# Segment softmax in the third layer of a graph network: one maximum per segment and group, 0/1 gates in the running sums

## The chip, the cores and the metric

One NeuronCore of a Trainium2 chip runs the whole program in one launch. The metric is the device time in microseconds (us), the median of 3 runs; smaller is better.

## The reference, cut to what matters

The program is four graph layers over 50,000 nodes and 25,000 edges, 128 features, in float32. The edges come sorted by their target `dst`. The third layer (`_L2_gnn_ref`) is the one that the change touches. For each edge it forms an attention weight for each of 8 heads and sums messages over all edges that end at the same node (a segment):

```python
att = jnp.sum(qe * k_rel, axis=-1) * pri_e / SQRT_DK              # (E, 8)
seg_max = jax.ops.segment_max(att, edge_dst, num_segments=n)
att_exp = jnp.exp(att - seg_max[edge_dst])
denom = jax.ops.segment_sum(att_exp, edge_dst, num_segments=n)
alpha = att_exp / (denom[edge_dst] + 1e-16)
aggr = jax.ops.segment_sum(alpha[:, :, None] * msg, edge_dst, num_segments=n)
h_new = _typed_proj(jax.nn.gelu(aggr, approximate=False), W_upd, b_upd, node_type)
out = h_new + x       # then a layer norm, a gain and a shift chosen by the node's type
```

Any value may stand in for `seg_max` as long as all edges of a segment share it, since it cancels in `alpha`. The other layers, with the norms between them, take the other two thirds of the time, and the change leaves their work alone.

## The kernel before

Edges are taken in 49 groups of `G` = 512 (`NGE` = 49), columns of tiles with the 128 features, or the 8 heads, on the partitions. The five stages follow one another (`first_done`, `second_done`, `third_done` separate them): layer 1, a sort with the node part of layer 2, layer 2, layer 3 (the profile's 1705 to 3024 us), layer 4. The eight PSUM banks are one tensor `bank`; most SBUF buffers are views into one tensor `arena`, so the trace calls nearly all of them `arena`.

Every engine runs its own list of steps. `sweep(n, parts)` writes the list out: a part `(1, place, step)` puts `step(g)` at the place `g + place`, and all are issued in order of place, so the decimals in the tables fix the order of the work on each engine by hand. Steps wait for one another with counting semaphores (`need(engine, E2[name], g)` waits until `name` has been signalled for group g, `landed` until a transfer has arrived). A number such as 1.46 is thus a place in the order, about in units of one group's time.

In the third layer one group passes through these steps (engine in brackets):

- GpSimd (POOL in the profile) gathers source and target rows (`gather_src2`, `gather_dst2`, four indirect DMAs each, L536) into rings `hs2` (4 buffers) and `hd2` (5 buffers); `gather_dst2(g)` waits for `var3` of g - 5, which `l2_sum` signals at the end of its statistics (L643) when it has done with `hd2`. `scatter_x3` writes finished rows to `x3` and `out` (eight indirect DMAs, L542) after `row`.
- SyncE loads the edge types and one-hot rows (`load_types`), the gates (`load_gate2`) and the rows `x2e` (`load_x2e`).
- TensorE turns the rows (`turn_s`, `turn_d`, L1345), forms key, value and query (`typed`, L1505 and L1506; three weight matrices by node type), applies the relation matrices (`relate_k`, `relate_v`, L1510), sums over the heads' features into the scores (`l2_att`, L1558), spreads weights of 8 heads over 128 partitions (`spread_a`, L1563; `spread_c`, L1568), turns the denominators (`l2_dent`, L1575; `l2_rden`, L1583), and computes gain and shift rows (`l2_affine`, L1362) and the update (`l2_update`, L1602, L1603).
- VectorE (DVE) masks by type (`masks`, L906, two passes each), multiplies query and key (`l2_prod`, L934), and does the softmax: `l2_max` scans a running maximum `mx` that restarts at each segment (L944; the gate `restart` adds -1e30 at the first edge of a segment), then forms two rows of exponents `ein`: score minus running maximum (L946), and the step of the running maximum from edge to edge plus the gate (L947, L949). ScalarE takes the exponential of both rows in one instruction, 8 x 1024 (`l2_exp`, through `copy`, L1135). The second row `eo[:, 1]` is the factor by which every sum so far is rescaled. `l2_den` scans the denominator with it (L956). `spread_c` brings it to 128 partitions, and `l2_agg` scans the messages with it (L976).
- Then come `l2_divide` (L983), the exact gelu on ScalarE, `l2_update`, `l2_sum` with the statistics (L994, L639, L643), `l2_shift3` (L653, L654), `l2_norm3` on ScalarE (L1126) and `l2_rows` (L1005 to L1007). `l2_rows(g)` waits for the rows `x2e` and, because `row2` has two buffers, until the scatter of group g - 2 has landed.

Of the kernel before, what the change touches and what calls it, by code (L numbers as in the profile page):

```python
# [5 lines left out]
F32 = mybir.dt.float32  # L6
I32 = mybir.dt.int32
BF16 = mybir.dt.bfloat16
# [3 lines left out]
P = 128  # L12
D = 128
T = 4
G = P * T
H = 8
# [100 lines left out]
def gnn(nc, NP, EP, a, w, scratch, out):  # L117
# [8 lines left out]
    with ctx:  # L126
# [109 lines left out]
        gateh = view([H, 3, 2, G])  # L236
        sT = view([P, K, G]); dT = view([P, K, G])
        km = view([P, K, G]); vm = view([P, K, G]); qT = view([P, G]); prod = view([P, G])
        mx = view([H, 2, G + 1]); ein = view([H, 2, G]); eo = view([H, 2, G]); den = view([H, 2, G])
# [47 lines left out]
        gate_2, type_in, x3_scat = keys_in.again(NGE, 1), ring("type_in", 3, 4), rec_scat.again(NGE, 2 * T)  # L287
# [70 lines left out]
        def _(sp):  # L358
# [5 lines left out]
            sp.dma_start(gates.rearrange("k (p n) -> p k n", p=EG), gatew[:]).then_inc(prep["gout"].sem, 16)  # L364
            sp.wait_ge(prep["gout"].sem, 16)
# [111 lines left out]
            def load_gate2(g):  # L477
                need(sp, E2["den"], g - 3)
                need(sp, E2["ein"], g - 3)
                sp.dma_start(gateh[:, g % 3], gates[:, g * G:(g + 1) * G].partition_broadcast(H)).then_inc(gate_2.sem(g), 16)  # L480
# [16 lines left out]
            sweep(NGE, [(1, 0, load_types), (1, 0.961, load_gate2), (1, 1.356, load_x2e)])  # L497
# [14 lines left out]
        def _(pool):  # L512
# [98 lines left out]
            sweep(NGE, [(1, 0, gather_src2), (1, 0.394, gather_dst2), (1, 7.42, scatter_x3)])  # L611
# [21 lines left out]
        def _(dve):  # L633
# [302 lines left out]
            def l2_max(g):  # L936
                b = g % 2
                restart = gateh[:, g % 3, 1, :]
# [33 lines left out]
            def l2_agg(g):  # L972
# [3 lines left out]
                nc.vector.tensor_tensor_scan(out=agg2[:, b, :], data0=bank[:, 1, :], data1=vA[:],  # L976
                                             initial=agg2[:, 1 - b, G - 1:G], op0=ALU.mult, op1=ALU.add).then_inc(E2["agg"].sem, 1)
# [22 lines left out]
            def l2_rows(g):  # L1000
# [13 lines left out]
            sweep(NGE, [(1, 0, l2_mask_src), (1, 0.516, l2_mask_dst), (1, 0.725, l2_mask_k), (1, 0.751, l2_mask_v),  # L1014
                        (1, 0.981, l2_prod), (1, 1.077, l2_max), (1, 1.198, l2_den), (1, 1.322, l2_rden),
                        (1, 1.496, l2_va), (1, 1.655, l2_agg), (1, 1.672, l2_divide), (1, 1.954, l2_mask_upd),
                        (1, 2.131, l2_sum), (1, 2.815, l2_shift3), (1, 3.049, l2_rows)])
# [100 lines left out]
        def _(act):  # L1118
# [164 lines left out]
            def l2_copy_v(g):  # L1283
# [3 lines left out]
            sweep(NGE, [(1, 0, l2_copy_s), (1, 0.254, l2_copy_k), (1, 0.461, l2_copy_d), (1, 0.855, l2_copy_v),  # L1287
                        (1, 0.964, l2_query), (1, 1.085, l2_exp), (1, 1.554, l2_weights), (1, 1.66, l2_spread_rden),
                        (1, 1.861, l2_gelu), (1, 2.09, l2_gain), (1, 2.75, l2_std3), (1, 3.048, l2_norm3)])
# [52 lines left out]
        def _(pe):  # L1342
# [217 lines left out]
            def spread_a(g):  # L1560
                need(pe, E2["eo"], g)
                need(pe, E2["cs"], min(g + 1, NGE - 1))
                nc.tensor.matmul(bank[:, 0, :], headT[:], eo[:, 0, :], start=True, stop=True).then_inc(E2["a"].sem, 1)  # L1563
# [25 lines left out]
            def l2_affine(g):  # L1589
                need(pe, E2["cv"], min(g + 1, NGE - 1))  # L1590
                need(pe, E2["qc"], min(g + 1, NGE - 1))
                landed(pe, type_in, g)
# [12 lines left out]
            sweep(NGE, [(1, 0, turn_s), (1, 0.33, l2_key), (1, 0.344, turn_d), (1, 0.663, l2_value),  # L1605
                        (1, 0.804, l2_query), (1, 0.882, relate_k), (1, 1.174, l2_att), (1, 1.312, relate_v),
                        (1, 1.46, spread_a), (1, 1.535, l2_dent), (1, 1.731, spread_c), (1, 1.763, l2_rden),
                        (1, 2.052, l2_affine), (1, 2.27, l2_update)])
# [90 lines left out]
```

## Time and profile before

| | |
|---|---|
| median of 3 runs | 3830.41 us (3830.4 to 3836.46) |
| the profiled execution's own time | 3833.68 us |
| its span, first to last instruction | 3831.9 us |
| mean granted TensorE clock | 0.83 of full |
| busy share over the span: PE, DVE, POOL, ACT | 79%, 74%, 69%, 53% |
| third layer, 1705 to 3024 us: PE, DVE, POOL, ACT busy | 1259, 907, 852, 602 us |

The busy shares are means over stages with different limits. A matmul's record runs past the point at which the next one starts, so the time that a matmul takes of its engine is read from start to start. A float32 matmul stands in the trace as two records (two passes). `issue` as a releaser stands for a wait for nothing that the profile shows.

### The profile page before, as it was taken

The page shows a single profiled execution, that of the slowest core. Times are in us where ns is not written, and L with a number is a line of the kernel's source. Part 1 is how long each engine was busy: PE and PEld are TensorE (multiplying, and loading weights), DVE is VectorE, ACT ScalarE, POOL GpSimd, SP SyncE. Part 2 cuts the span into 40 slices and gives each one's busy share as a digit, 9 for nine tenths or more (in the row PEclk, how much of TensorE's full clock was granted, in tenths as well). Part 3 has the DMA queues.
Part 4 walks back from the last instruction along what each step waited for, and adds up shares of the span by engine and source line. Part 5 has one row for each costly group of instructions (what it writes and reads, how often), then busy time and mean ns, then how long its engine had stood idle before and what let it go on. Part 6 is the DMA issues. An engine that isn't in the chain of part 4 may idle for free. (4 is left out here: it accounts for less than half of the span.)

```text
span 3831.9 us, 54284 instructions
## 1 busy us (share of the span) xinstructions
PE 3046.0 (79%) x12508; PEld 1723.8 (45%) x12508; DVE 2844.7 (74%) x10374; ACT 2041.1 (53%) x4310; POOL 2645.9 (69%) x2573
## 2 busy tenths in 40 slices
PE   6888888666758888869999999999999465555654
PEld 4666664222224555534444444444454243333432
DVE  8899998788877999976777677667777465555554
ACT  4677776454435555544444444444444365555553
POOL 7666664777777777765666666666665577777775
PEclk8899998667658999979999999999999666666566
DMA  5777775777777999972222222222222122222221
GB/s 188 235 243 244 245 245 200 223 236 236 231 238 243 323 328 336 340 271 71 58 74 78 68 81 81 71 82 75 81 84 67 36 48 47 48 48 48 47 47 34
DMA packets 407541, 572.70 MB, mean 149 GB/s; under 512 B 155859, under 2 KB 163623, under 8 KB 407223
## 3 DMA queue, kind: packets, MB, share of 16 engines
q1 hardware_dynamic: 325687, 432.74, 35.0%
q0 software_dynamic: 81536, 136.49, 12.6%
q8 instruction: 106, 1.74, 0.2%
q14 instruction: 212, 1.74, 0.1%
HBM read 327.51 MB, written 259.65 MB: 153 GB/s over the span
## 5 line engine op out<-in xcount | busy, mean ns | idle before, releaser
L536 POOL DMA_INDIRECT arena<-mem_h,idx x588 | 627.0, 1066 | 387.0 <-DVE n_out_mv L643 203.0
L1135 ACT ACTIVATE arena<-bank 128x512 f32<-128x512 f32 (+3 forms) x686 | 380.9, 574 | 503.8 <-PE bank L1434 187.4
L536 POOL DMA_INDIRECT arena<-in_xt,idx x392 | 398.9, 1018 | 192.0 <-issue 116.0
L542 POOL DMA_INDIRECT mem_h<-arena,sidx x392 | 398.2, 1016 | 181.2 <-issue 150.2
L1345 PE MATMUL bank<-ident,arena 128*128 128x128 f32 x1764 | 323.4, 314 | 250.9 <-ACT arena L1300 201.8
L536 POOL DMA_INDIRECT arena<-mem_x,arena x392 | 393.4, 1004 | 124.8 <-issue 122.7
L1345 PEld LDWEIGHTS bank<-ident,arena 128*128 128x128 f32 x1764 | 237.4, 160 | 413.0 <-ACT arena L1300 234.9
L1355 PE MATMUL bank<-W,arena 128*128 128x128 f32 x1960 | 401.1, 317 | 0.0
L906 DVE SCALAR_TENSOR_TENSOR arena<-arena 128x512 f32<-128x512 f32 (+1 forms) x490 | 311.5, 686 | 42.2 <-ACT arena L1135 42.2
L1355 PEld LDWEIGHTS bank<-W,arena 128*128 128x128 f32 x1960 | 312.6, 217 | 51.1 <-issue 50.4
L1135 ACT ACTIVATE arena<-arena 8x1024 f32<-8x1024 f32 x147 | 113.6, 773 | 413.9 <-DVE arena L949 297.8
L542 POOL DMA_INDIRECT mem_x<-arena,sidx x196 | 204.4, 1043 | 97.2 <-issue 58.9
L542 POOL DMA_INDIRECT out_x<-arena,sidx x196 | 219.3, 1119 | 59.7 <-issue 59.7
L1434 PE MATMUL bank<-arena 128*128 128x392 f32 x392 | 251.9, 789 | 9.4 <-DVE arena L804 7.0
L542 POOL DMA_INDIRECT out_x<-arena x196 | 207.2, 1057 | 72.9 <-issue 59.2
L1355 PE MATMUL bank<-Wr,arena 128*128 128x128 f32 x1176 | 249.0, 297 | 0.0
L573 POOL DMA_INDIRECT mem_rec<-arena x196 | 192.8, 984 | 59.8 <-issue 57.0
L1126 ACT ACTIVATE arena<-arena,n_edge_nb,n_edge_rs 128x128 f32<-128x128 f32 x392 | 160.9, 482 | 98.7 <-DVE n_edge_nb L654 96.7
L1355 PEld LDWEIGHTS bank<-Wr,arena 128*128 128x128 f32 x1176 | 199.1, 212 | 0.0
L1626 PE MATMUL bank<-arena,wtx 128*128 128x512 f32 x98 | 100.2, 1126 | 116.8 <-ACT arena L1305 116.0
L1026 DVE BATCH_NORM_STATS2 arena<-arena 128x6 f32<-128x128 f32 x392 | 83.7, 272 | 144.2 <-DMA arena<-mem_x,arena 143.9
L1602 PE MATMUL bank<-Wu,arena 128*128 128x128 f32 x1176 | 185.5, 295 | 2.8 <-DVE arena L906 2.8
(240 smaller groups left out, 7281.8 us busy)
## 6 DMA issues: line engine op xcount, KB each, us to landing
mem_h<-arena SPq DMA_DIRECT2D x196, 256.0 KB, 5.5
arena<-mem_x2n SPq DMA_DIRECT2D x196, 256.0 KB, 5.0
arena<-in_x SPq DMA_DIRECT2D x98, 256.0 KB
arena<-mem_gates SPq DMA_DIRECT2D x98, 256.0 KB, 5.2
mem_x2n<-arena SPq DMA_DIRECT2D x98, 256.0 KB
arena<-mem_h1e SPq DMA_DIRECT2D x98, 256.0 KB, 5.4
mem_h2n<-arena SPq DMA_DIRECT2D x98, 256.0 KB
arena<-mem_h2n SPq DMA_DIRECT2D x98, 256.0 KB
```

Of the source, the lines that this page charges most:

```text
L536: pool.indirect_dma_start(out=dst[:, t, :], out_offset=None, in_=table, in_offset=bass.IndirectOffsetOnAxis(ap=index[:, t:t + 1], axis=0), ...
L542: pool.indirect_dma_start(out=table, out_offset=bass.IndirectOffsetOnAxis(ap=index[:, t:t + 1], axis=0), in_=src[:, t, :], in_offset=None, ...
L573: pool.indirect_dma_start(out=rec, out_offset=bass.IndirectOffsetOnAxis(ap=posi[:, t:t + 1], axis=0), in_=ends[:, t, :], in_offset=None).t ...
L906: last = nc.vector.scalar_tensor_tensor(out=dst_[:, k, :], in0=types_, scalar=float(k), in1=src, op0=ALU.is_equal, op1=ALU.mult)
L1026: last = nc.vector.bn_stats(out=st[:, t, :], in_=src[:, t, :])
L1126: last = nc.scalar.activation(dst[t], src[t], func, bias=N.nb[:, k % 2, t:t + 1], scale=N.rs[:, k % 2, t:t + 1])
L1135: nc.scalar.activation(dst, src, func, **kw).then_inc(done.sem, 1)
L1345: last = nc.tensor.transpose(dst[:, t * P:(t + 1) * P], src[:, t, :], ident[:])
L1355: last = nc.tensor.matmul(dst[:, c], colsT[:, c], W[:], start=(bias is None and n == 0), stop=n == len(terms) - 1 and (bias is None or t = ...
L1434: last = nc.tensor.matmul(bank[:, 6 + b, 0:NHI], OLT[:, q % 2, b], sofar[:, q % 2, :], start=True, stop=True)
L1602: nc.tensor.matmul(bank[:, 6, c], gm[:, k, c], Wu[:, k, :], start=(k == 0), stop=False)
L1626: nc.tensor.matmul(bank[:, 2, :], wtx[:], hdT3[:, b, :], start=True, stop=False)
```

## The change

It computes the maximum otherwise. A first scan runs forward as before. A second one runs **backward** over its result (steps of -1) and carries each segment's last running maximum back to the segment's first edge in the group, so `mb` has one value for all edges of a segment within the group. Scores are exponentiated minus `mb`. Within a group the sums need no rescaling any more: their gates are 0 or 1 (`gate2`, loaded from memory on all 128 partitions). Only the value that a group takes over from the one before is rescaled, by one factor per head in column `G` of `eo`, through `den_in` and `agg_in`. The second exponent row goes, `spread_c` spreads one column in place of 512, and SyncE loads one more 256 KB tile per group. `gates` in memory gets one column more, with two transfers of 4 bytes at the start.

```diff
@@ load_gate2 (SyncE)
-                sp.dma_start(gateh[:, g % 3], gates[:, g * G:(g + 1) * G].partition_broadcast(H)).then_inc(gate_2.sem(g), 16)
+                sp.dma_start(gateh[:, g % 3], gates[1, g * G:(g + 1) * G + 1].partition_broadcast(H)).then_inc(gate_2.sem(g), 16)
+                need(sp, E2["agg"], g - 3)
+                sp.dma_start(gate2[:, g % 3], gates[0, g * G:(g + 1) * G].partition_broadcast(P)).then_inc(gate_2.sem(g), 16)
-            sweep(NGE, [(1, 0, load_types), (1, 0.961, load_gate2), (1, 1.356, load_x2e)])
+            sweep(NGE, [(1, 0, load_gate2), (1, 0.552, load_types), (1, 4.513, load_x2e)])
@@ GpSimd
-            sweep(NGE, [(1, 0, gather_src2), (1, 0.394, gather_dst2), (1, 7.42, scatter_x3)])
+            sweep(NGE, [(1, 0, gather_src2), (1, 0.571, gather_dst2), (1, 4.095, scatter_x3)])
@@ l2_max (VectorE)
-                own.step(nc.vector.tensor_copy(mx[:, b, 0:1], mx[:, 1 - b, G:G + 1]))
-                own.step(nc.vector.tensor_tensor_scan(out=mx[:, b, 1:G + 1], data0=restart, data1=att,
-                                                      initial=mx[:, b, 0:1], op0=ALU.add, op1=ALU.max))
-                nc.vector.tensor_tensor(out=ein[:, 0, :], in0=att, in1=mx[:, b, 1:G + 1], op=ALU.subtract)
-                own.step(nc.vector.tensor_tensor(out=ein[:, 1, :], in0=mx[:, b, 0:G], in1=mx[:, b, 1:G + 1],
-                                                 op=ALU.subtract))
-                nc.vector.tensor_tensor(out=ein[:, 1, :], in0=ein[:, 1, :], in1=restart, op=ALU.add).then_inc(E2["ein"].sem, 1)
+                own.step(nc.vector.tensor_tensor_scan(out=mx[:, b], data0=restart, data1=att,
+                                                      initial=mx[:, 1 - b, G - 1:G], op0=ALU.add, op1=ALU.max))
+                own.step(nc.vector.tensor_tensor_scan(out=mb[:, ::-1], data0=behind, data1=mx[:, b, ::-1],
+                                                      initial=NEVER, op0=ALU.add, op1=ALU.max))
+                nc.vector.scalar_tensor_tensor(out=ein[:, G:G + 1], in0=mx[:, 1 - b, G - 1:G], scalar=restart[:, 0:1],
+                                               in1=mb[:, 0:1], op0=ALU.add, op1=ALU.subtract)
+                nc.vector.tensor_tensor(out=ein[:, 0:G], in0=att, in1=mb[:], op=ALU.subtract).then_inc(E2["ein"].sem, 1)
@@ l2_den, l2_agg (VectorE)
-                nc.vector.tensor_tensor_scan(out=den[:, b, :], data0=eo[:, 1, :], data1=eo[:, 0, :],
-                                             initial=den[:, 1 - b, G - 1:G], op0=ALU.mult, op1=ALU.add).then_inc(E2["den"].sem, 1)
+                own.step(nc.vector.tensor_tensor(out=den_in[:], in0=den[:, 1 - b, G - 1:G], in1=eo[:, G:G + 1], op=ALU.mult))
+                nc.vector.tensor_tensor_scan(out=den[:, b, :], data0=gate2[0:H, g % 3], data1=eo[:, 0:G],
+                                             initial=den_in[:], op0=ALU.mult, op1=ALU.add).then_inc(E2["den"].sem, 1)
-                nc.vector.tensor_tensor_scan(out=agg2[:, b, :], data0=bank[:, 1, :], data1=vA[:],
-                                             initial=agg2[:, 1 - b, G - 1:G], op0=ALU.mult, op1=ALU.add).then_inc(E2["agg"].sem, 1)
+                own.step(nc.vector.tensor_tensor(out=agg_in[:], in0=agg2[:, 1 - b, G - 1:G], in1=bank[:, 1, 0:1], op=ALU.mult))
+                nc.vector.tensor_tensor_scan(out=agg2[:, b, :], data0=gate2[:, g % 3], data1=vA[:],
+                                             initial=agg_in[:], op0=ALU.mult, op1=ALU.add).then_inc(E2["agg"].sem, 1)
@@ spread_c (TensorE); l2_affine also waits for the gain copy of g - 1
-                nc.tensor.matmul(bank[:, 1, :], headT[:], eo[:, 1, :], start=True, stop=True).then_inc(E2["c"].sem, 1)
+                nc.tensor.matmul(bank[:, 1, 0:1], headT[:], eo[:, G:G + 1], start=True, stop=True).then_inc(E2["c"].sem, 1)
```

The order tables of all five engines have other numbers. What they move is shown at three places. All three are from the middle or the start of the third layer.

TensorE, one group in the steady part, before: from the spread weights of group g - 1 (128x512 through `headT`, L1563) to the next such row. L1575 is `l2_dent`, L1568 `spread_c`, L1583 `l2_rden`.

```order
L1563 MATMUL bank<-arena,headT 128x512
L1575 MATMUL bank<-ident,arena 128x8 x4
L1505 MATMUL bank<-arena,Wv 128x512 x3
L1506 MATMUL bank<-arena,tparts 128x512
L1568 MATMUL bank<-arena,headT 128x512
L1583 MATMUL bank<-ident,arena 128x128 x4
L1505 MATMUL bank<-arena,Wq 128x512 x3
L1506 MATMUL bank<-arena,tparts 128x512
L1510 MATMUL bank<-arena,Ra 128x512 x3
L1345 MATMUL bank<-ident,arena 128x128 x4
L1362 MATMUL bank<-tparts,arena 128x128 x8
L1558 MATMUL bank<-arena,head 8x512
```

And now (L1571 is `spread_a`, L1583 `l2_dent`, L1576 `spread_c`, L1591 `l2_rden`, L1518 the relation matrices, L1611 and L1612 the update):

```order
L1571 MATMUL bank<-arena,headT 128x512
L1513 MATMUL bank<-arena,Wv 128x512 x3
L1514 MATMUL bank<-arena,tparts 128x512
L1583 MATMUL bank<-ident,arena 128x8 x4
L1576 MATMUL bank<-arena,headT 128x1
L1513 MATMUL bank<-arena,Wq 128x512 x3
L1514 MATMUL bank<-arena,tparts 128x512
L1591 MATMUL bank<-ident,arena 128x128 x4
L1518 MATMUL bank<-arena,Ra 128x512 x3
L1353 MATMUL bank<-ident,arena 128x128 x4
L1370 MATMUL bank<-tparts,arena 128x128 x8
L1566 MATMUL bank<-arena,head 8x512
```

The value step (Wv) now stands between `spread_a` and `l2_dent`; `l2_dent` and the one-column `spread_c` stand together; and `l2_rden` comes after the query (Wq). Behind the last row Rm (`relate_v`) now comes ahead of the update, where it stood behind it.

VectorE, from the end of `l2_max` to the next product of query and key, before (L956 is `l2_den`, L962 and L964 `l2_rden`, L970 `l2_va`, L976 `l2_agg`, L906 the masks; the order prints a scan as SCALAR_TENSOR_TENSOR):

```order
L956 SCALAR_TENSOR_TENSOR arena<-arena 8x512
L962 TENSOR_SCALAR arena<-bank 128x32
L964 RECIPROCAL arena<-arena 128x32
L970 TENSOR_TENSOR arena<-bank,arena 128x512
L906 SCALAR_TENSOR_TENSOR arena<-arena 128x512 x2
L976 SCALAR_TENSOR_TENSOR arena<-bank,arena 128x512
L983 TENSOR_TENSOR arena<-bank,arena 128x512
L906 SCALAR_TENSOR_TENSOR arena<-arena 128x512 x4
L653 RECIPROCAL n_out_rs<-n_out_sd 128x4
L654 SCALAR_TENSOR_TENSOR n_out_nb<-n_out_mv,n_out_rs 128x4
L906 SCALAR_TENSOR_TENSOR arena<-arena 128x512 x2
L934 TENSOR_TENSOR arena<-bank,arena 128x512
```

And now (L977 is `l2_va`, L969 and L971 `l2_rden`, L983 and L984 `l2_agg`, L991 `l2_divide`, L911 the masks, L939 the product):

```order
L977 TENSOR_TENSOR arena<-bank,arena 128x512
L911 SCALAR_TENSOR_TENSOR arena<-arena 128x512 x4
L969 TENSOR_SCALAR arena<-bank 128x32
L971 RECIPROCAL arena<-arena 128x32
L983 TENSOR_TENSOR arena<-arena,bank 128x1
L984 SCALAR_TENSOR_TENSOR arena<-arena 128x512
L991 TENSOR_TENSOR arena<-bank,arena 128x512
L658 RECIPROCAL n_out_rs<-n_out_sd 128x4
L659 SCALAR_TENSOR_TENSOR n_out_nb<-n_out_mv,n_out_rs 128x4
L911 SCALAR_TENSOR_TENSOR arena<-arena 128x512 x2
L939 TENSOR_TENSOR arena<-bank,arena 128x512
```

Between divide and product there are now two mask passes where there were six.

GpSimd, the start of the third layer, before: gathers, then the first scatter of group 0.

```order
L536 DMA arena<-mem_h,idx 128x128 x64
L542 DMA mem_x<-arena,sidx 50176x128 x4
L542 DMA out_x<-arena,sidx 50176x128 x4
L536 DMA arena<-mem_h,idx 128x128 x8
L542 DMA mem_x<-arena,sidx 50176x128 x4
```

And now:

```order
L541 DMA arena<-mem_h,idx 128x128 x36
L547 DMA mem_x<-arena,sidx 50176x128 x4
L547 DMA out_x<-arena,sidx 50176x128 x4
L541 DMA arena<-mem_h,idx 128x128 x8
L547 DMA mem_x<-arena,sidx 50176x128 x4
```

64 gathers (sources and targets of groups 0 to 7) stood ahead of the scatter of group 0; now 36 do (sources 0 to 4, targets 0 to 3). In the steady part `scatter_x3(g)` therefore stands behind `gather_dst2(g + 7)` before, which waits for `var3` of g + 2, and behind `gather_src2(g + 4)` now, with `gather_dst2(g + 4)` after it.

## Rows read from the trace of the kernel before

**Rows 1.** Busy time in the steady part of the third layer.
```profile
core 0: us, PE busy (x) PEld busy (x) DVE busy (x) ACT busy (x) POOL busy (x), PEclk, DMA share, GB/s
1757.00:2980.00 1223.00, 1198.51 (x4449) 600.80 (x4448) 864.09 (x1684) 574.40 (x841) 787.79 (x721) 0.96 0.26 75
```

**Rows 2.** Score matmuls (`l2_att`), whole run: durations min/median/max, first and last start.
```profile
L1558 PE MATMUL bank<-arena,head x98: 592/594/597, 1734.7 to 2983.3; 128*8 128x512 f32 x98
```

**Rows 3.** Timeline of TensorE, one group without a wait: start, us, what.
```profile
2674.51 1.02 PE L1558 MATMUL bank<-arena,head 128*8 128x512 f32 x2
...
2686.77 0.95 PE L1575 MATMUL bank<-ident,arena 8*128 8x8 f32 x8
2687.64 2.84 PE L1505 MATMUL bank<-arena,Wv 128*128 128x512 f32 x6
...
2690.65 1.02 PE L1568 MATMUL bank<-arena,headT 8*128 8x512 f32 x2
2691.59 0.66 PE L1583 MATMUL bank<-ident,arena 128*128 128x128 f32 x4
2692.09 2.74 PE L1505 MATMUL bank<-arena,Wq 128*128 128x512 f32 x6
...
2695.08 2.84 PE L1510 MATMUL bank<-arena,Ra 128*128 128x512 f32 x6
...
2698.83 1.03 PE L1558 MATMUL bank<-arena,head 128*8 128x512 f32 x2
```

**Rows 4.** Timeline of POOL, one turn of its loop and the next start.
```profile
2632.53 1.12 POOL L536 DMA_INDIRECT arena<-mem_h,idx  x1 [4.08 <-DVE n_out_mv L643]
...
2647.83 0.98 POOL L542 DMA_INDIRECT out_x<-arena,sidx  x1 [0.30 <-issue]
...
2658.63 1.12 POOL L536 DMA_INDIRECT arena<-mem_h,idx  x1 [4.09 <-DVE n_out_mv L643]
```

**Rows 5.** Timeline of VectorE in the same turn.
```profile
2650.22 0.69 DVE L1005 TENSOR_TENSOR arena<-arena 128x512 f32<-128x512 f32 x1 [3.54 <-DMA out_x<-arena,sidx]
```

**Rows 6.** Waits in the steady part: us in total, times, longest.
```profile
POOL arena L536 <- DVE n_out_mv L643: 203.0, 44, 16.0
DVE arena L976 <- PE bank L1568: 125.5, 47, 4.6
DVE arena L1005 <- DMA out_x<-arena,sidx: 94.5, 35, 3.5
```

**Rows 7.** Busy time and granted clock of two short stretches.
```profile
2600.00:2607.00 7.00, 6.73 (x22) 2.87 (x20) 6.09 (x14) 3.51 (x5) 2.60 (x3) 1.00 0.62 179
2607.00:2612.00 5.00, 5.00 (x12) 2.01 (x12) 2.29 (x5) 2.21 (x3) 3.78 (x5) 0.66 0.15 39
```

**Rows 8.** Timeline of TensorE there, and the same place one group later.
```profile
2606.48 1.03 PE L1575 MATMUL bank<-ident,arena 8*128 8x8 f32 x8 [0.27 <-DVE arena L956]
2607.44 4.54 PE L1505 MATMUL bank<-arena,Wv 128*128 128x512 f32 x6
...
2633.93 2.84 PE L1505 MATMUL bank<-arena,Wv 128*128 128x512 f32 x6
```

**Rows 9.** Groups by form in the steady part: busy us, mean ns, idle before.
```profile
L536 POOL DMA_INDIRECT arena<-mem_h,idx x353 | 388.4, 1100 | 297.3 <-DVE n_out_mv L643 203.0 <-issue 94.2
L542 POOL DMA_INDIRECT out_x<-arena,sidx x184 | 207.2, 1126 | 56.1 <-issue 56.1
L542 POOL DMA_INDIRECT mem_x<-arena,sidx x184 | 192.2, 1045 | 75.9 <-issue 55.5 <-DVE arena L1007 20.5
L944 DVE TENSOR_TENSOR_SCAN arena<-arena,bank 8x512 f32<-8x512 f32 x47 | 59.6, 1268 | 1.7
L949 DVE TENSOR_TENSOR arena<-arena 8x512 f32<-8x512 f32 x47 | 32.0, 680 | 1.6
L934 DVE TENSOR_TENSOR arena<-bank,arena 128x512 f32<-128x512 f32 x46 | 31.8, 691 | 12.5 <-PE bank L1510 12.5
```

**Rows 10.** Transfers of the rows `x2e`, whole run.
```profile
DMA to landing us min/median/max: 3.6/4.4/7.7
```

More of the change, by code:

```diff
@@ L235, in gnn @@
         tyb = view([P, 3, 2, G]); ohT = view([KK, 3, 2, G], BF16); eb = view([P, 3, G], I32)
-        gateh = view([H, 3, 2, G])
+        gateh = view([H, 3, G + 1]); gate2 = view([P, 3, G])
         sT = view([P, K, G]); dT = view([P, K, G])
         km = view([P, K, G]); vm = view([P, K, G]); qT = view([P, G]); prod = view([P, G])
-        mx = view([H, 2, G + 1]); ein = view([H, 2, G]); eo = view([H, 2, G]); den = view([H, 2, G])
+        mx = view([H, 2, G]); mb = view([H, G]); ein = view([H, G + 1]); eo = view([H, G + 1])
+        den_in = view([H, 1]); agg_in = view([P, 1]); den = view([H, 2, G])
         rr = view([P, T, H]); rb = view([P, T, H, DK])
@@ L286, in gnn @@
         src2, dst2, x2_back = src1.again(NGE, T), ring("dst2", 5, T), h1_back.again(NGE, 1)
-        gate_2, type_in, x3_scat = keys_in.again(NGE, 1), ring("type_in", 3, 4), rec_scat.again(NGE, 2 * T)
+        gate_2, type_in, x3_scat = keys_in.again(NGE, 2), ring("type_in", 3, 4), rec_scat.again(NGE, 2 * T)
         four = 16 * T
@@ L363, in _ @@
             sp.wait_ge(prep["gate"].sem, 1)
-            sp.dma_start(gates.rearrange("k (p n) -> p k n", p=EG), gatew[:]).then_inc(prep["gout"].sem, 16)
-            sp.wait_ge(prep["gout"].sem, 16)
+            sp.dma_start(gates[:, 0:EP].rearrange("k (p n) -> p k n", p=EG), gatew[:]).then_inc(prep["gout"].sem, 16)
+            for k in range(2):
+                sp.dma_start(gates[k:k + 1, EP:EP + 1], gatew[0:1, k, 0:1]).then_inc(prep["gout"].sem, 16)
+            sp.wait_ge(prep["gout"].sem, 48)
             def load_gate0(g):
@@ L937, in l2_max @@
                 b = g % 2
-                restart = gateh[:, g % 3, 1, :]
+                restart = gateh[:, g % 3, 0:G]
+                behind = gateh[:, g % 3, G:0:-1]
                 landed(dve, gate_2, g)
@@ L1013, in _ @@
             dve.wait_ge(weights, 3)
[L1014 to L1017, printed above, removed]
+            sweep(NGE, [(1, 0, l2_mask_src), (1, 0.374, l2_mask_dst), (1, 0.405, l2_mask_k), (1, 0.685, l2_mask_v),
+                        (1, 0.916, l2_prod), (1, 1.122, l2_max), (1, 1.259, l2_den), (1, 1.34, l2_va),
+                        (1, 1.496, l2_rden), (1, 1.515, l2_agg), (1, 1.612, l2_divide), (1, 2.009, l2_mask_upd),
+                        (1, 2.271, l2_sum), (1, 2.671, l2_shift3), (1, 3.212, l2_rows)])
             third_done(dve)
@@ L1286, in l2_copy_v @@
                 copy(vm[:, 0, :], bank[:, 3, :], E2["cv"])
-            sweep(NGE, [(1, 0, l2_copy_s), (1, 0.254, l2_copy_k), (1, 0.461, l2_copy_d), (1, 0.855, l2_copy_v),
-                        (1, 0.964, l2_query), (1, 1.085, l2_exp), (1, 1.554, l2_weights), (1, 1.66, l2_spread_rden),
-                        (1, 1.861, l2_gelu), (1, 2.09, l2_gain), (1, 2.75, l2_std3), (1, 3.048, l2_norm3)])
+            sweep(NGE, [(1, 0, l2_copy_s), (1, 0.421, l2_copy_d), (1, 0.473, l2_copy_k), (1, 0.694, l2_copy_v),
+                        (1, 0.883, l2_query), (1, 1.159, l2_exp), (1, 1.384, l2_weights), (1, 1.655, l2_spread_rden),
+                        (1, 1.894, l2_gelu), (1, 2.312, l2_gain), (1, 2.696, l2_std3), (1, 3.084, l2_norm3)])
             third_done(act)
@@ L1562, in spread_a @@
                 need(pe, E2["cs"], min(g + 1, NGE - 1))
-                nc.tensor.matmul(bank[:, 0, :], headT[:], eo[:, 0, :], start=True, stop=True).then_inc(E2["a"].sem, 1)
+                nc.tensor.matmul(bank[:, 0, :], headT[:], eo[:, 0:G], start=True, stop=True).then_inc(E2["a"].sem, 1)
             def spread_c(g):
@@ L1591, in l2_affine @@
                 need(pe, E2["qc"], min(g + 1, NGE - 1))
+                need(pe, E2["ubgc"], g - 1)
                 landed(pe, type_in, g)
@@ L1604, in l2_update @@
                 last.then_inc(E2["u"].sem, 1)
[L1605 to L1608, printed above, removed]
+            sweep(NGE, [(1, 0, turn_s), (1, 0.299, l2_key), (1, 0.361, turn_d), (1, 0.68, l2_value),
+                        (1, 0.748, l2_query), (1, 0.938, relate_k), (1, 1.1, l2_att), (1, 1.129, relate_v),
+                        (1, 1.51, spread_a), (1, 1.694, l2_dent), (1, 1.697, spread_c), (1, 1.814, l2_rden),
+                        (1, 2.044, l2_affine), (1, 2.195, l2_update)])
             third_done(pe)
@@ L1692 @@
               "h2n": ((NP, D), F32), "x2e": ((EP, D), F32), "x3": ((NP, D), F32), "rec": ((EP + 2, 2), I32),
-              "gates": ((2, EP), F32), "kinds": ((NF,), F32), "hot_e": ((KK, NF), BF16), "hot_n": ((KK, NP), BF16)}
+              "gates": ((2, EP + 1), F32), "kinds": ((NF,), F32), "hot_e": ((KK, NF), BF16), "hot_n": ((KK, NP), BF16)}
     scratch = {n: nc.dram_tensor("mem_" + n, shape, dt, kind="Internal").ap() for n, (shape, dt) in shapes.items()}
```

## The prediction

> **What bounds the kernel now.** I read the busy time by stretch first. In the steady part of the third layer TensorE is busy 1198.5 of 1223 us, VectorE 864, POOL 788, the DMA engines a quarter, at a mean granted clock of 0.96 [rows 1]. That looks like TensorE alone. The score matmuls give the length of a group: 49 groups of two records, the first record of the last group 0.4 us before the 2983.3 of the row, so (2982.9 - 1734.7)/48 = 26.00 us [rows 2]. But a group without a wait, at full clock, takes TensorE only 2698.83 - 2674.51 = 24.32 us [rows 3]. So 26.00 - 24.32 = 1.68 us per group are something else.
>
> The timelines of POOL and VectorE show what. POOL starts a `gather_dst2` at 2632.53, released by the statistics of `l2_sum`, issues 4 gathers and 8 scatters back to back, and ends them at 2648.81 [rows 4]. `l2_rows` on VectorE has waited 3.54 us for that scatter and starts at 2650.22 [rows 5]. Behind it stand `l2_max`, `l2_sum` and the statistics, and these release the next gather at 2658.63 [rows 4]. That is a **closed loop**: 16.28 us of POOL, 1.41 landing, 8.41 back to POOL, together 26.10. Both its waits stand in the list, 44 times 203.0 us and 35 times 94.5 us in 47 groups [rows 6]. The loop sets the pace in most groups.
>
> The second thing is the **clock**. In the stretch up to 2607 it is 1.00 (2.4 GHz), in the next 5 us 0.66, so part of them at 1.2 GHz [rows 7]. The engine had just run `spread_a` and `l2_dent`, both with 8 of 128 rows, and waited 0.27 us; the value step then takes 4.54 us where it takes 2.84 a group later [rows 8], 1.70 lost. Over the steady part 0.96 means 8% of 1223 us at half clock, half of that lost: 49 us, 1.0 us per group [rows 1]. These losses lie beside the loop, not on top of it.
>
> **The change part by part, per group.**
>
> *TensorE.* `spread_c` takes 2691.59 - 2690.65 = 0.94 us from start to start [rows 3]. With one column it is two passes that still load 8x128 weights. The nearest row is `l2_dent`, eight such passes in 2687.64 - 2686.77 = 0.87, so 0.11 each and 0.22 for two [rows 3]. The low end is nothing, the high end the present 0.94. I take 0.22: 24.32 - 0.94 + 0.22 = **23.60**, between 23.4 and 24.3.
>
> *VectorE.* The forward scan stays. The backward scan is bounded below by one plain pass over 8x512, 0.68, and above by two forward scans, 2.54; I take the forward scan's 1.27, as a step of -1 reads as many elements [rows 9]. Two 8x512 passes go, 1.36, with the one-element copy [rows 9]. Three tiny operations with their waits come, some 0.2 each by the gaps around the copy. The sum is near +0.4 on 864/47 = 18.4 [rows 1], so 18.8 of 23.6: not the bound. `l2_agg` keeps its scan.
>
> *ScalarE.* The exponential has 513 columns in place of 1024. It is busy 574 of 1223 us [rows 1]; what it saves lies beside other work.
>
> *POOL and its loop.* The scatter of g now stands ahead of the gather of g + 4, which waits for `var3` of g - 1, long signalled. `l2_rows(g + 2)` finds the scatter of g landed more than a group ago. The loop opens, and POOL needs only its own work: 8 x 1.100 + 4 x 1.126 + 4 x 1.045 = 17.5, with a gap of 0.30 behind each of 16, so **22.3** [rows 9, 4]. That is under 23.6 by 1.3. The last target gather is issued some 7 us before `turn_d` wants it.
>
> *TensorE's new waits.* The six mask passes between divide and product become two. The chain behind `l2_rden` is then divide 0.61, `l2_shift3` 0.29 and two passes 1.29 from start to start, 2.2. It must fit between the end of `l2_rden` and of Ra: 0.50 + 2.84 - 0.66 = 2.68 [rows 3]. It fits with 0.5 to spare; today the product waits 12.5/46 = 0.27 for TensorE [rows 9]. The denominator, 0.27 late in the row [rows 8], gains the whole value step as cover (3.0 us). If that were gone, `l2_dent` would wait as now. The added wait of `l2_affine` is for a gain copy of the group before and costs nothing.
>
> *Clock.* The value step, 128 rows, now separates `spread_a` from `l2_dent`. The low stretch that preceded the fall is split, and its idle time should go. I expect few falls.
>
> *SyncE.* One more 256 KB tile per group raises the traffic by about an eighth on DMA engines that are a quarter busy [rows 1]. Nothing waits for it that a load three groups ahead does not cover. The two transfers of 4 bytes at the start cost 0 to 3 us, and I take 1. Filling and draining stay: the last scatters follow the last rows as before.
>
> *Sum.* I allow 0.2 us per group of small waits over 23.6: 23.8. The third layer gains 48 x (26.00 - 23.8) = 106 us, less 1. Against the profiled execution's 3833.7 this is 3728.7; the median of the runs is 3.3 lower, so **3725**. Of the 106, the matmul gives 0.72 x 48 = 35 and the order of work the rest.
>
> **Rivals.**
>
> *The clock still falls in every group.* `l2_dent` and the one-column `spread_c` stand together, 1.1 us with almost nothing in the array, then the query. For it: the fall in the trace came behind just such work. Against: no idle time and full matmuls on both sides. Price 1.70: 23.6 + 1.7 = 25.3, gain 34 us, 3797; with a fall in every second group 24.5, gain 72, 3758. The Trainium skill ("TensorE: Matmul & The Clock Gate", What's actually happening) says that a monitor sets the clock by how busy the array has been, and by that rule taking 511 columns out speaks against this change. Chance 0.13.
>
> *POOL becomes the bound.* An indirect DMA takes POOL 0.98 at its quickest and 1.05 to 1.13 on average [rows 4, 9]; something holds it up at times, and VectorE is busy 71% there [rows 1]. The change adds a scan with both inputs in SBUF and turns `l2_agg` into one. If each holds up POOL once for its length, 22.3 + 2.5 = 24.8, gain 58, 3773. The Trainium skill ("GPSIMD Engine Reference", Specifications) names contention on the SBUF interface with VectorE operations of two SBUF inputs, which the mean of 1.10 against 0.98 fits. Against: most VectorE operations there are of this kind already. Chance 0.12.
>
> *A chain on VectorE turns out late* by 0.5 us a group, between `l2_rden` and the product or because the backward scan costs 2.5: 24.3, gain 82, 3749. This lies within the range. Chance 0.12.
>
> *Slower.* `load_x2e(g)` now stands behind `load_gate2(g + 4)`, which waits for `l2_agg(g + 1)`. `l2_rows(g)` waits for these rows, and stands ahead of `l2_den(g + 2)` and so of `l2_agg(g + 2)`: a new closed loop. Its part on VectorE is about 12 us (rows, denominator, sum, statistics, `l2_va`, four mask passes, `l2_rden`, the scan), its part on SyncE three issues, 1 us, and the landing, 4.4 at the median and 7.7 at most [rows 10]. That makes 17 to 21, below 23.6. It decides the pace from a landing of 10.6 us and makes the kernel slower from 13: with 15 us, 28 per group, +96 us, 3926. For it: bigger traffic in front of it. Against: no landing in the trace is that long. Chance 0.05, with other waits that eat the whole gain 0.04 more, near 3830.
>
> *The change does not do what it says*: the loop through `var3` stays, since POOL's list is the same turn of three steps. Then the group stays near 25.5 and only small parts come, 3806. The distance between gather and scatter speaks against it. Chance 0.04.
>
> **Numbers.** Forecast 0.50, the rivals as above. The likeliest gives 3725. The low end is a group of 23.5, 3712; the high end takes in the late chain, POOL and half of the clock's falls, 3780. Between them lie 8 in 10. A difference of 0.2%, 8 us, is about what a measurement of this kernel can tell from none. Faster 0.90, same 0.03, slower 0.07.
>
> **What would show it.** The score matmuls 23.6 to 24.0 us apart; the waits of POOL for `n_out_mv` and of `l2_rows` for `out_x` gone; a granted clock of 0.99 or more in the steady part; `spread_c` at 0.2; a backward scan of 1.27; POOL idle for 1 to 1.5 us per group. I am wrong if POOL is never idle, if the query or the value step takes 4.5 us in many groups, or if `l2_rows` waits for `mem_x2e`.

## The result, and the profile after

The changed kernel takes 3720.35 us (median of 4 runs, 3718.94 to 3723.09) against 3830.4: ratio 0.9714, 95% interval 0.9696 to 0.9732. The forecast was 3725 in a range of 3712 to 3780. The score matmuls, the busy time of the steady part, and lines of the waits answer to [rows 2], [rows 1] and [rows 6].

The source view of the score matmuls, changed kernel (durations min/median/max in ns, first and last start):

```profile
L1566 PE MATMUL bank<-arena,head x98: 593/594/596, 1729.3 to 2863.7; 128*8 128x512 f32 x98
```

Busy time by stretch, changed kernel:

```profile
core 0: us, PE busy (x) PEld busy (x) DVE busy (x) ACT busy (x) POOL busy (x), PEclk, DMA share, GB/s
1757.00:2870.00 1113.00, 1112.76 (x4455) 576.61 (x4453) 873.18 (x1738) 554.18 (x845) 851.84 (x724) 1.00 0.31 93
```

Waits in that stretch, changed kernel (us in total, times, longest):

```profile
DVE arena L991 <- PE bank L1591: 95.9, 47, 2.4
DVE arena L977 <- ACT arena L1143: 77.9, 47, 2.9
...
POOL mem_x L547 <- DVE arena L1015: 39.8, 2, 33.3
...
DVE arena L939 <- PE bank L1518: 15.8, 46, 0.3
```

A group takes (2863.3 - 1729.3)/48 = 23.63 us where it took 26.00, which is 114 us over 48 groups. This mean takes in the first interval, 19.62 us; all the others but the last are 23.71 or 23.72. The profiled spans differ by 3831.9 - 3721.4 = 110.5: 5 us less lie before the first score matmul, 9 more behind the last. Of these 9, 3 are the draining of the layer and 6 layer 4, whose work is the same; a second profile of the changed kernel (span 3714.8) has 23.63 per group too and 5 us less behind the last score matmul. So all of the gain is in the length of a group. Both waits of the loop, POOL for `n_out_mv` and `l2_rows` for `out_x`, are gone from the list, and the granted clock of the steady part is 1.00, 2.4 GHz.

TensorE, one group of the changed kernel, the part that answers to [rows 3]:

```profile
2199.46 1.02 PE L1566 MATMUL bank<-arena,head 128*8 128x512 f32 x2
...
2210.76 1.12 PE L1571 MATMUL bank<-arena,headT 8*128 8x512 f32 x2
2211.82 2.85 PE L1513 MATMUL bank<-arena,Wv 128*128 128x512 f32 x6
2214.59 0.39 PE L1514 MATMUL bank<-arena,tparts 9*128 9x512 bf16 x1
2214.82 0.95 PE L1583 MATMUL bank<-ident,arena 8*128 8x8 f32 x8
2215.63 0.36 PE L1576 MATMUL bank<-arena,headT 8*128 8x1 f32 x2
2215.92 2.85 PE L1513 MATMUL bank<-arena,Wq 128*128 128x512 f32 x6
...
2223.17 1.03 PE L1566 MATMUL bank<-arena,head 128*8 128x512 f32 x2
```

No row of the group has an idle time before it. From score matmul to score matmul it is 23.71 us; `spread_c`, start to start, is 2215.92 - 2215.63 = 0.29 where it was 0.94.

Groups by form in that stretch, changed kernel, answering to [rows 9] (busy us, mean ns, idle before):

```profile
L541 POOL DMA_INDIRECT arena<-mem_h,idx x356 | 438.6, 1232 | 108.6 <-issue 108.6
L547 POOL DMA_INDIRECT out_x<-arena,sidx x184 | 228.8, 1244 | 56.1 <-issue 56.1
L547 POOL DMA_INDIRECT mem_x<-arena,sidx x184 | 184.4, 1002 | 95.3 <-issue 55.5 <-DVE arena L1015 39.8
...
L949 DVE TENSOR_TENSOR_SCAN arena<-arena,bank 8x512 f32<-8x512 f32 x47 | 59.3, 1261 | 0.0
L951 DVE TENSOR_TENSOR_SCAN arena<-arena 8x512 f32<-8x512 f32 x47 | 57.0, 1214 | 1.6
...
L955 DVE TENSOR_TENSOR arena<-bank,arena 8x512 f32<-8x512 f32 x47 | 31.6, 672 | 0.0
```

The backward scan (L951) takes 1.21 us, a little less than the forward one. POOL is the surprise: its indirect DMAs have become longer, 8 x 1.232 + 4 x 1.244 + 4 x 1.002 + 16 x 0.30 = 23.6 us per group, and of the 39.8 us that it waits for `l2_rows`, 33.3 are one wait at the start. Two engines now look full. The experiments had to say which of them sets the time, and which part of the change gave what.

### The profile page after: what moved, and what is told of

Read it like the earlier page. It is cut to its first block and busy times, and to the rows that moved or that the text cites. A ratio compares the mean times of both kernels' runs of the same rounds, so it can differ in the third digit from the quotient of the medians.

```text
span 3721.4 us, 54432 instructions
## 1 busy us (share of the span) xinstructions
PE 2946.9 (79%) x12508; PEld 1695.7 (46%) x12508; DVE 2849.9 (77%) x10423; ACT 2019.7 (54%) x4310; POOL 2716.5 (73%) x2573
## 5 line engine op out<-in xcount | busy, mean ns | idle before, releaser
L541 POOL DMA_INDIRECT arena<-mem_h,idx x588 | 676.0, 1150 | 191.8 <-issue 180.0
L911 DVE SCALAR_TENSOR_TENSOR arena<-arena 128x512 f32<-128x512 f32 (+1 forms) x490 | 308.1, 687 | 42.1 <-ACT arena L1143 41.9
L547 POOL DMA_INDIRECT out_x<-arena,sidx x196 | 242.1, 1235 | 59.7 <-issue 59.7
L547 POOL DMA_INDIRECT mem_x<-arena,sidx x196 | 196.5, 1003 | 112.5 <-issue 58.2
L1143 ACT ACTIVATE arena<-arena 8x513 f32<-8x513 f32 x147 | 92.7, 630 | 296.7 <-DVE arena L955 152.4
L1313 ACT ACTIVATE arena<-bank 128x512 f32<-128x512 f32 x147 | 81.6, 589 | 191.5 <-PE bank L1636 191.3
```

The lines of the kernel that those rows point to most:

```text
L541: pool.indirect_dma_start(out=dst[:, t, :], out_offset=None, in_=table, in_offset=bass.IndirectOffsetOnAxis(ap=index[:, t:t + 1], axis=0), ...
L547: pool.indirect_dma_start(out=table, out_offset=bass.IndirectOffsetOnAxis(ap=index[:, t:t + 1], axis=0), in_=src[:, t, :], in_offset=None, ...
L911: last = nc.vector.scalar_tensor_tensor(out=dst_[:, k, :], in0=types_, scalar=float(k), in1=src, op0=ALU.is_equal, op1=ALU.mult)
L1143: nc.scalar.activation(dst, src, func, **kw).then_inc(done.sem, 1)
L1313: nc.scalar.activation(dst, src, func, **kw).then_inc(S[ready].sem, 1)
```

## The experiments

Theory A is that of the prediction: POOL's loop and the falling clock paced the kernel, the order of the work removes both, and TensorE is then the bound. Rivals: B, the cheaper arithmetic gives the gain; C, POOL sets the pace of the changed kernel; D, its scans hold POOL up; and two theories of why the clock no longer falls.

### Which part of the change gives the gain

Four kernels take one part each. `order_only` is the kernel before with all five new tables, `math_only` the change with all five old ones:

```diff
-            sweep(NGE, [(1, 0, gather_src2), (1, 0.394, gather_dst2), (1, 7.42, scatter_x3)])
+            sweep(NGE, [(1, 0, gather_src2), (1, 0.571, gather_dst2), (1, 4.095, scatter_x3)])
...
```

> The computation of before with the order tables of all five engines taken from the change (and the wait in l2_affine that goes with them). Theory A (POOL's loop and the clock set the pace before, the order removes both): only spread_c stays at 0.94 us, so 24.4 to 24.7 us per group, 3755 to 3765 us. Theory B (the cheaper arithmetic gives the gain): about 3830 us, and the waits of POOL for n_out_mv stay.

> The computation of the change with the order tables of before on all five engines. Theory A: the loop POOL, l2_rows, l2_max, l2_sum, POOL stays closed and is hardly shorter, so 25.6 to 26.0 us per group, 3810 to 3830 us, with both waits of the loop still in the list. Theory B: most of the 110 us, 3720 to 3760 us.

`pool_only` is the kernel before with the one line above, `math_pool` the changed kernel with that line new and the other four tables old:

> The kernel before with GpSimd's table alone from the change. Theory A: POOL's waits for n_out_mv and those of l2_rows for out_x go; TensorE keeps its order and with it part of the clock's falls behind spread_a and l2_dent, so 24.4 (no fall left) to 25.4 us per group (falls as before), 3753 to 3802 us. Theory B: 3830 us.

> The change with the tables of before on SyncE, VectorE, ScalarE and TensorE, and GpSimd's table alone from the change. Theory A (POOL's order opens the loop, and the arithmetic pays once TensorE is the bound): TensorE needs 23.7 per group, and the 8-row matmuls spread_a and l2_dent still stand together, so some falls of the clock as before: 23.8 to 24.8 us per group, 3725 to 3775 us. Theory E (the tables of the other engines are needed for the new arithmetic): above 3790 us.

Measured, with the length of a group from the first and last score matmul of each trace:

| kernel | us | ratio to before, 95% interval | us per group | granted clock |
|---|---|---|---|---|
| before | 3831 to 3835 | | 26.00 | 0.96 |
| new arithmetic alone | 3862.18 | 1.0081 (1.0064 to 1.0097) | 26.66 | 0.94 |
| POOL's table alone | 3768.72 | 0.9830 (0.9813 to 0.9846) | 24.66 | 0.98 |
| all tables, old arithmetic | 3778.29 | 0.9857 (0.9840 to 0.9873) | 24.83 | 0.98 |
| new arithmetic and POOL's table | 3729.13 | 0.9735 (0.9720 to 0.9750) | 23.83 | 1.00 |
| the whole change | 3720.35 | 0.9714 (0.9696 to 0.9732) | 23.63 | 1.00 |

POOL's line alone gives 65 us, well inside what A said. All tables with the old arithmetic take 3778 us, 13 more than the 3765 at which A's range ended: the clock still falls there, as shown below. The arithmetic alone does not gain nothing, as A had it, it **costs** 28 us. On top of POOL's line it gives 36 to 40 (by the ratios or by the length of a group), and the other four tables together 8 or 9 more; the whole change gives 110. With the old arithmetic the four other tables give nothing, and rather cost a little (24.83 against 24.66). So B is wrong, and the two parts are worth more together than apart.

Why the arithmetic alone costs time is in its loop. POOL and VectorE of `math_only`, timeline of one turn:

```profile
2618.44 1.30 POOL L541 DMA_INDIRECT arena<-mem_h,idx  x1 [3.97 <-DVE n_out_mv L648]
...
2645.66 1.30 POOL L541 DMA_INDIRECT arena<-mem_h,idx  x1 [3.97 <-DVE n_out_mv L648]
```

```profile
2637.37 0.69 DVE L1013 TENSOR_TENSOR arena<-arena 128x512 f32<-128x512 f32 x1 [3.54 <-DMA out_x<-arena,sidx]
```

The turn is 27.22 us. VectorE's part, 2645.66 - 2637.37 = 8.29, is 0.12 shorter than in [rows 5]. POOL's part with the landing, 2637.37 - 2618.44 = 18.93, is 1.24 longer than the 17.69 of [rows 4, 5]. The same twelve DMAs take longer: in this turn the second and the fourth scatter take 1.70 and 1.50 us where they took 1.00 and 0.98. The second one starts 0.40 us after `l2_agg` (L984), which now reads two SBUF inputs; over the stretch, DMAs that start during this scan take up to 1.99 us, where those that start during the old scan, with one input in PSUM (L976), take 1.02 at most. TensorE's saving cannot show, because TensorE was not what the loop waited for.

### The loop closed again

> The change with GpSimd's table of before (scatter at 7.42, behind the gather of g + 7). Theory A: the loop closes again, POOL waits for n_out_mv and l2_rows for out_x, 26 to 27 us per group, 3830 to 3880 us: all of the gain is lost. Theory B (the rest of the change carries a good part by itself): 3770 us or less.

3793.10 us (ratio 0.9884, 0.9858 to 0.9909), 25.12 per group. Waits of this kernel, 1757 to 2850:

```profile
DVE arena L1013 <- DMA out_x<-arena,sidx: 135.9, 40, 6.3
POOL arena L541 <- DVE n_out_mv L648: 134.4, 42, 12.7
```

Both waits of the loop are back, so the one line does close it, and 73 of the 110 us go. The other 37 stay (against the kernel before measured beside this run it is 41), which A had not foreseen; it had 3830 us or more. VectorE's timeline tells why:

```profile
2209.45 0.69 DVE L1013 TENSOR_TENSOR arena<-arena 128x512 f32<-128x512 f32 x1 [6.20 <-DMA out_x<-arena,sidx]
2214.59 0.38 DVE L648 BATCH_NORM_AGGREGATE n_out_mv<-n_out_st 128x2 f32<-128x6 f32 x4
```

POOL starts its next gather at 2215.81. From `l2_rows` back to POOL it is 6.36 us where it was 8.41: in the new order of VectorE `l2_max` stands ahead of `l2_rows` and no longer inside the loop; `l2_den` with its scan of 1.27 us stands there instead. The tables of the other engines shorten the loop; POOL's opens it.

### Is TensorE the bound, or POOL?

POOL's eight scatters become four. The kernel then leaves out the third layer's writes to `out`, and `l2_rows` awaits four landings in place of eight:

```diff
-                for target in (x3, out):
-                    scatter(target, sidx[:, g, :], row2[:, g % 2], x3_scat.sem(g))
+                scatter(x3, sidx[:, g, :], row2[:, g % 2], x3_scat.sem(g))
```

> The change, with the third layer's finished rows scattered into x3 alone and not into out: four indirect DMAs less per group, some 6 us of POOL's work (the output then lacks these rows' values where layer 4 does not write again). Theory A (TensorE alone bounds the changed kernel, POOL keeps up by chance): 23.6 us per group, 3715 to 3722 us, POOL idle 5 us per group. Rival C (POOL, which is never idle there, sets the pace or shares it): faster than the change by 0.5 us per group or more, below 3700 us.

3716.86 us (0.9690, 0.9669 to 0.9711), 23.63 per group as before. POOL waits 331.8 us for `l2_rows`:

```profile
POOL mem_x L547 <- DVE arena L1014: 331.8, 46, 32.0
```

A quarter of its DMAs taken from an engine that is never idle changes nothing in the length of a group (the draining is shorter, 38.5 against 44.4 us from the last score matmul to layer 4). C is wrong.

More work on VectorE, the backward scan done twice:

> The change with the backward scan done twice, 1.3 us more on VectorE per group. Theory A with room on VectorE (l2_va waits 1.7 us per group for ScalarE in the changed kernel): 3720 to 3730 us. Rival D (each scan with both inputs in SBUF holds POOL up, and POOL has no time to spare): POOL's work grows from 23.6 by about 1 us per group, +25 to +60 us, 3745 to 3780 us, with a longer mean of its indirect DMAs.

3720.28 us (0.9706, 0.9683 to 0.9729), 23.63 per group. The waits of `l2_va` for ScalarE, 77.9 us in the changed kernel, are down to 18.8 (1757 to 2850), so the second scan filled that room. POOL's means are 1.229, 1.105 and 1.146 for gathers, `x3` and `out`, which makes 23.6 us per group again. D had this at 24.6. A second backward scan does not add to POOL's time.

More work on TensorE, `spread_c` with 512 columns again:

```diff
-                nc.tensor.matmul(bank[:, 1, 0:1], headT[:], eo[:, G:G + 1], start=True, stop=True).then_inc(E2["c"].sem, 1)
+                nc.tensor.matmul(bank[:, 1, :], headT[:], eo[:, G:G + 1].to_broadcast([H, G]), start=True, stop=True).then_inc(E2["c"].sem, 1)
```

> The change with spread_c as 512 columns again (the one factor repeated), so 0.72 us more on TensorE per group and nothing else. Theory A (TensorE is the bound of the changed kernel): +0.72 x 48 = 35 us, 3755 us. Rival C (POOL, which is never idle in the changed kernel's trace, sets its pace at 23.7): less than 15 us more, 3720 to 3735 us, since TensorE has room behind POOL.

3783.84 us (0.9871, 0.9855 to 0.9888), 24.92 per group: +63 us over the change, not +35. TensorE is the bound, and the matmul's width costs more than its own time. TensorE in this kernel, timeline:

```profile
2113.95 0.95 PE L1583 MATMUL bank<-ident,arena 8*128 8x8 f32 x8
2114.76 1.10 PE L1576 MATMUL bank<-arena,headT 8*128 8x512 f32 x2
2115.79 4.54 PE L1513 MATMUL bank<-arena,Wq 128*128 128x512 f32 x6
```

Start to start `spread_c` is 1.03 us, 0.74 more than with one column: 0.74 x 48 = 36 us, as expected. Most of the other 27 are the clock. In 15 of the 47 intervals behind the first, all with a query of 4.17 to 4.54 us in place of 2.85, a group takes 26.05 to 26.16 us, in the others 24.46: some 25 us. The mean granted clock of 1757 to 2870 is 0.98, where the changed kernel has 1.00. There is no idle time before the fall. Just ahead of it stand `l2_dent` and the wide `spread_c`, both with 8 of 128 rows, and ahead of these the value step at full clock.

### What makes the clock fall

One matmul of 128 rows ahead of the one-column `spread_c`:

```diff
+                nc.tensor.matmul(bank[:, 1, 0:K * D], ident[:], Wu[:].rearrange("p k d -> p (k d)"), start=True, stop=True)
                 nc.tensor.matmul(bank[:, 1, 0:1], headT[:], eo[:, G:G + 1], start=True, stop=True).then_inc(E2["c"].sem, 1)
```

> The change with one more float32 matmul of 128 rows and 384 columns ahead of the one-column spread_c (its result is overwritten or not read), some 0.64 to 0.7 us on TensorE per group, where the wide spread_c of an earlier run added 0.72 with 8 rows. Clock theory (what counts before a fall is how many rows of the array work, not how many columns pass): no half-clock stretch, +31 to 34 us over the change, 3750 to 3757 us. Rival (any lengthening of that place brings the falls back): 3775 to 3785 us, as with the wide spread_c.

3764.14 us (0.9820, 0.9805 to 0.9835), 24.56 per group. Busy time by stretch:

```profile
1757.00:2870.00 1113.00, 1113.00 (x4381) 572.41 (x4379) 847.08 (x1670) 534.43 (x812) 820.48 (x705) 1.00 0.30 90
```

The clock stays at 1.00. The length is 0.93 more per group, not 0.7: the matmul takes 0.84 from start to start. So the place got longer by more than with the wide `spread_c` (0.93 against 0.74), and yet no fall. What differs is the rows at work, 128 in the matmul that was added, and that it stands between the two 8-row steps. No run tells these two apart.

> The change with l2_dent back at place 1.52, right behind spread_a and ahead of the value step, same work. Clock theory (the clock falls behind a stretch in which the 8-row matmuls stand together): half-clock stretches return, in a fifth to a half of the groups at 1.7 us each, 3735 to 3765 us, granted clock 0.96 to 0.98. Rival (the falls before came from TensorE's idle time and not from the order of its work): 3720 us, clock 1.00, since the denominator is ready in time here too.

```diff
-                        (1, 1.51, spread_a), (1, 1.694, l2_dent), (1, 1.697, spread_c), (1, 1.814, l2_rden),
+                        (1, 1.51, spread_a), (1, 1.52, l2_dent), (1, 1.697, spread_c), (1, 1.814, l2_rden),
```

3728.75 us (0.9723, 0.9701 to 0.9745), 23.80 per group, granted clock 0.99. TensorE, timeline:

```profile
2021.76 1.12 PE L1571 MATMUL bank<-arena,headT 8*128 8x512 f32 x2
2022.73 0.95 PE L1583 MATMUL bank<-ident,arena 8*128 8x8 f32 x8
2023.61 4.51 PE L1513 MATMUL bank<-arena,Wv 128*128 128x512 f32 x6
```

The falls return without any idle time, in 7 groups of 25.3 us. This is fewer than expected: +8 us, not +15 to +45. The groups without a fall are 0.1 us shorter than in the change, 23.61 against 23.71. To see what each part does to the falls, count as falls the value and query steps that take over 4.1 us in place of 2.85, from 1757 to 2863 us of each trace:

| kernel | falls | at the step | granted clock | TensorE idle |
|---|---|---|---|---|
| before | 21 | value | 0.96 | yes |
| POOL's table alone | 12 | value | 0.98 | no |
| all tables, old arithmetic | 13 | query | 0.98 | no |
| new arithmetic and POOL's table | 3 | value | 1.00 | 6 us |
| the change with `l2_dent` beside `spread_a` | 7 | value | 0.99 | no |
| the change with the wide `spread_c` | 14 | query | 0.98 | no |
| the change | 0 | | 1.00 | no |

POOL's table alone leaves arithmetic and TensorE's order as they were and takes away TensorE's waits [rows 8]; 9 of the 21 falls go with them. With the old arithmetic the new order does not lower the number, it moves the falls to the query, behind `l2_dent` and the wide `spread_c`. With the new arithmetic few or none are left in either order. So the waits and the 8-row work that stands together both matter, and the narrow `spread_c` removes more falls than the order does. This does not settle it: the groups of one kernel have the same work, yet the fall comes in every third group with the wide `spread_c` and in every sixth with `l2_dent` moved. What picks the group stays open.

### A try to go further

Since TensorE is the bound, `l2_affine` was given four matmuls of 256 columns in place of eight of 128, with the gain copy transposed to match:

```diff
-                type_rows(4, edge_hot(g), 1)
-                type_rows(3, edge_hot(g), 2).then_inc(E2["ubg"].sem, 1)
+                oh = edge_hot(g)
+                for t in range(T):
+                    last = nc.tensor.matmul(bank[:, 3 + t // 2, (t % 2) * 2 * D:(t % 2 + 1) * 2 * D], oh(t),
+                                            tparts[:, 4:6, :].rearrange("k c d -> k (c d)"), start=True, stop=True)
+                last.then_inc(E2["ubg"].sem, 1)
```

> The change with gain and shift rows in four matmuls of 256 columns in place of eight of 128. TensorE is the bound, so what it saves there shows in full: 0.54 us become some 0.43, 0.1 us per group, 5 us, 3712 to 3718 us. If the matmuls' start-to-start does not shrink, or the transposed gain copy (0.1 us longer at most on ScalarE) turns up on the path: 3720 us or more.

> The change itself once more, as the level for the three runs beside it: 3718 to 3724 us, whatever the theory.

3720.69 us (0.9708, 0.9694 to 0.9721) beside 3721.41 for the change itself (0.9714, 0.9700 to 0.9727): no difference. From the step's start to the score matmul it takes 0.54 us, and 0.55 in the change:

```profile
2221.69 0.61 PE L1604 MATMUL bank<-tparts,arena 9*128 9x256 bf16 x4
2222.23 1.03 PE L1566 MATMUL bank<-arena,head 128*8 128x512 f32 x2
```

The time goes with the columns, 1024 in both, and not with the number of matmuls. No run that does the whole work was faster than the change beyond the noise.

## Why the prediction came out, and where it was off

*The time.* 3725 forecast, 3720 measured; 23.8 us per group forecast, 23.63 measured. Part of this closeness is luck: the 0.2 us allowed for small waits did not come, the group itself is 0.1 longer than the sum, and the split below was wrong.

*TensorE as the bound at 23.60.* A group takes 23.71. `spread_c` was put at 0.22 and takes 0.29. Both sides were tried: less POOL work and more VectorE work change nothing, more TensorE work shows in full.

*The loop.* Its reading was right: POOL's line alone opens it and gives 65 us, and putting the line back closes it.

*The clock.* Forecast: few falls; measured: none to two digits. The reason given, that the value step now separates `spread_a` from `l2_dent`, was only a part. With that order and the old arithmetic no value step is slow any more, but 13 queries are, where POOL's line alone has 12 slow value steps. They go once `spread_c` is one column wide. The prediction's rival, that taking the columns out lets the clock fall, went the wrong way: the clock rose with the columns gone. 0.74 us more of 8-row work brought falls, 0.93 us more with a 128-row matmul in it brought none. The Trainium skill ("TensorE: Matmul & The Clock Gate", What's actually happening) says that the clock is set by how busy the engine has been; TensorE has no idle time in either of these two runs, at granted clocks of 0.98 and 1.00, so its busy time alone does not tell them apart.

*The split of the gain.* This step missed. It put the matmul at 35 us and the order at the rest, 71. On top of POOL's line the arithmetic gives 36 to 40, so the size is near; but it was added as if it held anywhere, and without POOL's line it costs 28 us. Of the 71, POOL's line alone gives 65; the other four tables give 8 or 9 with the new arithmetic and nothing with the old.

*POOL at 22.3 us with 1 to 1.5 idle.* This step missed as well. POOL's part is 23.6 and it is never idle; the text had said that this would show it wrong. The contention of the second rival is there, but it does not go by the number of scans. In VectorE's new order, POOL's 699 instructions of 1757 to 2870 us take 750.12 us with the old arithmetic (1.07 each), and 697 take 788.98 with the new one and the wide `spread_c` (1.13). In VectorE's old order, with POOL's line new, it is 1.07 with the old arithmetic and 1.08 with the new, and POOL waits 121.9 us for `l2_rows` there. So the added scan costs POOL next to nothing in that order, and a part of 22.3 us would have been right (16 x 1.08 + 16 x 0.30 = 22.1). The durations go with which DMAs start during which VectorE operation. The rival's price was wrong too. It would have made 24.8 per group, and runs with a quarter less POOL work or a second backward scan have 23.63.

*VectorE's chain to the product* was forecast with 0.5 us to spare; the product still waits 0.34 us for TensorE in the changed kernel (15.8 us in 46 times), as it did before (0.27). *The slower rival*, `l2_rows` waiting for `x2e`, did not occur: no such wait stands in the list.

Why do POOL's DMAs stretch to just the length of a group? In the changed kernel, and with the second backward scan too, `scatter_x3` starts 1.18 us after the end of `l2_rows` in every steady group, though the list shows no wait. VectorE and POOL, changed kernel:

```profile
2206.85 0.69 DVE L1015 TENSOR_TENSOR arena<-arena 128x512 f32<-128x512 f32 x1
2207.26 1.15 POOL L541 DMA_INDIRECT arena<-mem_h,idx  x1 [0.30 <-issue]
2208.72 1.02 POOL L547 DMA_INDIRECT mem_x<-arena,sidx  x1 [0.30 <-issue]
```

The gather ahead of the scatter starts during the last operation of `l2_rows`, and ends 0.86 to 0.89 us after that operation's end in all 44 such groups; the scatter follows 0.30 later. Where POOL waits openly, with half the scatters, the scatter starts 0.88 after the end of `l2_rows`. So the length is a hold-up by VectorE. A gather held to a fixed point behind VectorE's operation ends there whether it starts a little sooner or later, which would keep POOL in step with VectorE. This last step is argued from the trace and was not tested.

## What to carry to other kernels

Before pricing what an edit saves on the busiest engine, look for a closed loop through two in-order engines: two waits that occur in nearly every turn, whose segments add up to the length of a turn. While it is closed, work taken off another engine gains nothing, and a small slowdown on it is paid in full; what opens it may be one engine's line in an order table. And look at where matmuls with few rows stand together or next to a wait: in this kernel they cost their own time, and in some groups the half clock of the full matmuls behind them.

## What the runs showed of the hardware that was not expected

- In the changed kernel an indirect DMA on POOL that starts within a VectorE scan with both inputs in SBUF (L951, L963, L984) ends 0.79 to 0.85 us after the scan's end. 44 DMAs start 0.06 to 0.09 us after the start of the backward scan (L951) and take 1.95 to 1.97 us, where the shortest take 0.98. As many start 0.05 or 0.06 us into the forward scan (L949), which has one input in PSUM, and take 0.99 to 1.01. VectorE and POOL:

```profile
2202.13 1.26 DVE L949 TENSOR_TENSOR_SCAN arena<-arena,bank 8x512 f32<-8x512 f32 x1
2202.19 1.00 POOL L541 DMA_INDIRECT arena<-mem_h,idx  x1 [0.30 <-issue]
...
2203.43 1.22 DVE L951 TENSOR_TENSOR_SCAN arena<-arena 8x512 f32<-8x512 f32 x1
2203.49 1.97 POOL L541 DMA_INDIRECT arena<-mem_h,idx  x1 [0.30 <-issue]
```

  The Trainium skill ("GPSIMD Engine Reference", Specifications) names contention of GpSimd with VectorE instructions of two SBUF inputs; these rows agree.
- A scan that runs backward, with steps of -1 on both inputs and the output, takes 1.21 us over 8x512, no more than forward (1.26).
- The clock fell behind 8-row matmuls with no idle time at all (14 times in 1106 us with the wide `spread_c`), and did not fall behind a longer stretch that held a 128-row matmul of 384 columns.
- bf16 matmuls of 9 rows: eight of 128 columns take 0.55 us from the first one's start to the next step, four of 256 take 0.54.
